# Attention pipeline of a fused block: the shifted stages placed in whole slots, or four steps ahead of them

## The edit

Everything from the shifted scores on (shifted scores, exponentials, masks, values, outputs and their copies) stands four steps earlier against the scores: a group's shifted scores begin at step 7 of the slot that follows its scores, not at step 0 of the one after. The matmul of the maxima and its copy move from step 5 to step 4. The transposes of y and the output projection move four steps up as well. No operation is added, dropped or resized.

```diff
@@ -81,7 +81,10 @@
 S_BANKS, P_BANKS = 4, 2
 VALUES_AT = [3, 5, 7, 9]
 OUTPUTS_AT, HEADS_AT = 2, 3
-MAXIMA_AT = 5
+MAXIMA_AT = 4
+
+
+AHEAD = 4
 
 
 SUMS_AT, STATS_AT, AGGR_AT, DEVIATION_AT = (1, 5), [(2, 0), (2, 2), (2, 4), (2, 6)], (2, 8), (3, 9)
@@ -96,8 +99,8 @@
 MIDDLE_AT = [(pos + 1, 6) for pos in range(TILES)]
 LOW_AT = [(pos + 1, 7) for pos in range(TILES)]
 
-Y_AT = [(3, 5), (3, 7)]
-PROJ_AT = [(3, 9), (3, 10)]
+Y_AT = [(3, 1), (3, 3)]
+PROJ_AT = [(3, 5), (3, 6)]
 
 
 
@@ -113,6 +116,10 @@
 JOBS = {}
 for name, places in (("x", X_AT), ("qkv", PROJECT_AT), ("v", V_AT), ("y", Y_AT), ("proj", PROJ_AT)):
     JOBS.update({step: (name, j) for j, step in enumerate(places)})
+
+
+def ahead(slot, i):
+    return divmod(UNITS_S * slot + i + AHEAD, UNITS_S)
 
 
 def live(b, g):
@@ -664,6 +671,7 @@
 
                 def iteration(b):
                     for slot, i in STEPS:
+                        s, u = ahead(slot, i)
                         key = JOBS.get((slot, i))
                         if key and present(key[0], b):
                             job(b, key)
@@ -671,12 +679,12 @@
                             scores(b, slot, i)
                         if i == MAXIMA_AT and live(b, slot - 1):
                             maxima(*group(b, slot - 1))
-                        if i == OUTPUTS_AT and live(b, slot - 4):
-                            outputs(*group(b, slot - 4))
-                        if i < UNITS_P and live(b, slot - 2):
-                            shifted(*group(b, slot - 2), i)
-                        if i in VALUES_AT and live(b, slot - 3):
-                            values(*group(b, slot - 3), VALUES_AT.index(i))
+                        if u == OUTPUTS_AT and live(b, s - 4):
+                            outputs(*group(b, s - 4))
+                        if u < UNITS_P and live(b, s - 2):
+                            shifted(*group(b, s - 2), u)
+                        if u in VALUES_AT and live(b, s - 3):
+                            values(*group(b, s - 3), VALUES_AT.index(u))
 
                 pe.wait_ge(h_done, PRIMED + HT * B)
                 pe.wait_ge(const_b, 3)
@@ -974,8 +983,8 @@
                             read_job(b, key)
                         if i == UNITS_S - 1 and present("s", b):
                             split_max(b, slot)
-                        if i == HEADS_AT and live(b, slot - 4):
-                            heads_out(b - 1, slot)
+                        if u == HEADS_AT and live(b, s - 4):
+                            heads_out(b + (s - 4) // KV, s % KV)
                         if present("x", b + 1):
                             n, c = b + B + 2, (b + 2) % B
                             if (slot, i) == SUMS_AT:
@@ -1150,8 +1159,9 @@
 
                 def iteration(b):
                     for slot, i in STEPS:
-                        if i == 0 and live(b, slot - 4):
-                            copy_outputs(b - 1, slot)
+                        s, u = ahead(slot, i)
+                        if u == 0 and live(b, s - 4):
+                            copy_outputs(b + (s - 4) // KV, s % KV)
                         key = JOBS.get((slot, i))
                         if key and present(key[0], b):
                             read_job(b, key)
@@ -1160,8 +1170,8 @@
                                 high_q(b + 1, HIGH_AT.index((slot, i)))
                             if (slot, i) in MIDDLE_AT:
                                 middle_q(b + 1, MIDDLE_AT.index((slot, i)))
-                        if i < UNITS_P and live(b, slot - 2):
-                            exps(b + (slot - 2) // KV, (slot - 2) % KV, i)
+                        if u < UNITS_P and live(b, s - 2):
+                            exps(b + (s - 2) // KV, (s - 2) % KV, u)
                         if i == MAXIMA_AT and live(b, slot - 1):
                             copy_max(b + (slot - 1) // KV, (slot - 1) % KV)
 
@@ -1312,19 +1322,20 @@
 
                 def iteration(b):
                     for slot, i in STEPS:
+                        s, u = ahead(slot, i)
                         if i == 0 and live(b, slot - 1):
                             take_values(b + (slot - 1) // KV, (slot - 1) % KV)
-                        if live(b, slot - 2):
-                            at = KV * b + slot - 2
+                        if live(b, s - 2):
+                            at = KV * b + s - 2
                             exps = UNITS_P * at
-                            if i == 4:
+                            if u == 4:
                                 wait_exp(exps + 4)
                                 mask(at, 0, 4, 0, 512)
-                            if i == 8:
+                            if u == 8:
                                 wait_exp(exps + 8)
                                 mask(at, 4, 4, 0, 512)
                                 mask(at, 4, 4, 384, 512)
-                            if i == 10:
+                            if u == 10:
                                 wait_exp(exps + 10)
                                 mask(at, 8, 4, 0, 256)
                         if present("qkv", b):
```

## The computation

```python
x = x + 0.5 * ffn(layernorm(x))
q, k = rope(heads(layernorm(x) @ Wq)), rope(heads(layernorm(x) @ Wk))   # 16 and 4 heads of 16
v = heads(layernorm(x) @ Wv)                                            # 4 heads of 16
scores = where(causal, q @ k.T / 4, finfo.min)
x = x + (softmax(scores) @ v) @ Wproj
x = x + 0.5 * ffn(layernorm(x))

def ffn(x):
    return (silu(x @ Wg.T) * (x @ Wu.T)) @ Wd.T     # hidden 704, W = (w_int - 128) * scale
```

## The kernel as it stood

| | |
|---|---|
| time, median of 3 (lowest to highest) | 435.19 us (434.69 to 435.38) |
| the profiled execution: time, span | 435.16 us, 433.4 us |
| PE busy | 362.6 us (84%) |
| DVE busy | 291.3 us (67%) |
| ACT busy | 213.8 us (49%) |
| POOL busy | 198.8 us (46%) |
| mean granted PE clock | 0.939 |
| from `mT` DMA issue to landing, median | 1.8 us |

### Its profile

One profiled execution on the slowest core, in us unless ns is written; L12 is line 12 of the kernel. 1 busy time (PEld: TensorE's weight loads), 2 busy tenths in 40 slices (PEclk: granted clock), 3 DMA queues, 4 the chain that ended last, 5 costly groups with the idle time before them and its releaser, 6 DMA issues. The chain is left out here.

```text
span 433.4 us, 6889 instructions
## 1 busy us (share of the span) xinstructions
PE 362.6 (84%) x2409; PEld 244.4 (56%) x2409; DVE 291.3 (67%) x586; ACT 213.8 (49%) x379; POOL 198.8 (46%) x240
## 2 busy tenths in 40 slices
PE   1599699979758786989889898899998569999992
PEld 1478587868535332545454454554552458878772
DVE  3959377938768795698776987787841326769532
ACT  2344244534412465566645676466757225455440
POOL 1515445363852666167742677322223016354342
PEclk9889989998959698899998999999999989999996
DMA  8800000021463344115341053411000000101011
GB/s 248 267 0 2 3 0 2 0 51 24 142 186 97 106 128 126 34 52 171 99 146 35 31 171 100 147 37 39 4 2 1 0 3 2 48 1 48 1 48 48
DMA packets 24306, 28.77 MB, mean 66 GB/s; under 512 B 5072, under 2 KB 20432, under 8 KB 24272
## 3 DMA queue, kind: packets, MB, share of 16 engines
q1 hardware_dynamic: 24272, 28.33, 21.9%
HBM read 13.44 MB, written 11.53 MB: 58 GB/s over the span
## 5 line engine op out<-in xcount | busy, mean ns | idle before, releaser
L919 DVE TENSOR_REDUCE mneg<-bank 128x1 f32<-128x384 f32 (+3 forms) x176 | 106.7, 636 | 37.2 <-PE bank L609 36.6
L1135 ACT ACTIVATE pT<-bank 128x512 f32<-128x512 f32 x160 | 90.5, 595 | 47.5 <-PE bank L633 47.1
L1253 POOL TENSOR_TENSOR hl<-hf,hh 128x512 fp32r<-128x512 f32 (+1 forms) x48 | 62.4, 1304 | 100.2 <-ACT hh L1074 100.1
L414 PE MATMUL bank<-xh,guh 128*128 128x512 f32 x176 | 73.0, 415 | 7.9 <-issue 7.9
L1301 POOL TENSOR_SCALAR_AFFINE_SELECT pT<-pT 128x512 f32<-128x512 f32 x64 | 39.8, 638 | 78.1 <-ACT pT L1135 78.0
L604 PE MATMUL bank<-kst,qst 96*128 96x128 bf16 (+3 forms) x256 | 65.8, 316 | 11.7 <-DMA qst<-expand 5.8
L1066 ACT ACTIVATE sg<-bank,s_gu 128x512 f32<-128x512 f32 (+1 forms) x48 | 33.1, 689 | 82.3 <-PE bank L416 73.4
L416 PE MATMUL bank<-xl,guh 128*128 128x512 f32 x176 | 71.7, 407 | 0.0
L633 PE MATMUL bank<-qst,kst 99*128 99x512 bf16 (+3 forms) x256 | 62.6, 309 | 6.8 <-ACT pT L1135 3.6
L414 PE MATMUL bank<-dh,hh 128*128 128x256 f32 (+1 forms) x192 | 51.4, 297 | 12.1 <-POOL hl L1253 11.5
L802 DVE SCALAR_TENSOR_TENSOR hf<-bank,s_gu,sg 128x512 f32<-128x512 f32 (+1 forms) x48 | 35.6, 746 | 37.6 <-PE bank L416 23.3
(11 more groups left out here) (127 smaller groups left out, 534.3 us busy)
## 6 DMA issues: line engine op xcount, KB each, us to landing
qst<-expand SPq DMA_DIRECT2D x16, 384.0 KB, 4.1
expand<-parts SPq DMA_DIRECT2D x12, 384.0 KB, 3.1
q_swap<-q_raw SPq DMA_DIRECT2D x24, 128.0 KB, 2.4
expand<-parts SPq DMA_DIRECT2D x12, 256.0 KB, 3.3
out_dram<-X SPq DMA_DIRECT2D x4, 512.0 KB, 2.9
X<-L_attn_x_dram SPq DMA_DIRECT2D x1, 1536.0 KB, 9.5
expand<-parts SPq DMA_DIRECT2D x12, 128.0 KB, 3.2
kst<-expand SPq DMA_DIRECT2D x4, 384.0 KB, 3.7
```

The source lines that it names most:

```text
L414: pe.matmul(acc, ah, bh, start=start, stop=False, skip_group_check=check)
L919: dve.tensor_reduce(mneg[:, g % 2, heads[0]:heads[-1] + 1, j], acc[:, 0:keys * len(heads)].rearrange("p (a k) -> p a k", k=keys), AX.X, AL ...
L1135: act.activation(pT[:, g % 2, i, :], p_bank[w % P_BANKS][:, :], ACT.Exp, scale=float(HD) ** -0.5).then_inc(exp_done, 1)
L1253: pool.tensor_tensor(hl[0:rows, i, :], hf[0:rows, i % 2, :], hh[0:rows, i, :].bitcast(F32), ALU.subtract).then_inc(hl_done, 1)
```

## Forecast, written ahead of the run

It took PE to bound the kernel, busy 149.90 of 165 us from 155 to 320 us. Stalls of 19, about 3 and about 4 us made 26 us, less 10 us of relief: +16 us, 451 us, range 438 to 461.

## On the chip

The edit cost 6.2% of the run time.

The changed kernel takes 462.13 us (median of 9 runs, 458.32 to 465.75) against 434.27 us for the kernel before in the same comparisons (median of 10): ratio 1.062, 95% interval 1.058 to 1.066. That is 27.9 us slower. The ratio is taken over the fast executions alone, so it differs a little from that of the two medians. The profiled execution took 460.71 us with a span of 459.0 us, against a span of 433.4 us before.

What follows compares the result with a forecast made beforehand.

Steps and rivals of the forecast that it cites:

- The deadline and the stall's length: Middle slots: maxima take 4.5 us to reach qst, PE crosses the three steps left in 2.1 us, so it stalls 2.4 us.
- eight such stalls: Eight slots after the first with no projection in these steps: PE stalls 2.4 us in each, 19 us.
- slots that stall less: Slots with a projection or an x transpose in these steps: smaller stalls, about 3 us together.
- the first group: Its shifted scores can't start before 145.85 us, and three steps of scores now wait behind them: about 4 us.
- The relief: Taken off the 26 us: 10 us, as stalls let DVE and ACT catch up and query loads are released earlier.
- The drain: End of the kernel: it hangs on the same chain from the last maxima, so four steps' lead gains nothing.
- The way to faster: Maxima arrive in time, no stall left, four steps leave the drain: about 4 us, 431 us; chance of faster 0.12.

## Afterwards

### Why the prediction was right about the stall and too small in its size

**What it said.** It forecast slower, 451 us with a range of 438 to 461. The time is 462.13 us, so the direction was right and the time lies outside the range: +27.9 us where +16 us had been forecast.

**The main cause.** The change leaves three pipeline steps between the matmul that turns a group's row maxima around and the shifted scores that need them in `qst`. The matmul, ACT's copy and the three DMAs take 4.2 us in a middle slot and PE crosses the three steps in 1.8 us, so PE, which runs in order, stands still in 11 of 16 groups: 31.3 us of waits instead of 2.8. The lower clock behind most of these stalls adds 10.4 us of busy time. With the shifted scores made not to read the maxima's rows, in otherwise the same order, the kernel took 429.6 us, and the kernel before with the same edit 433.1 us; with the maxima moved up by two steps it took 437.8 us with 11.6 us of waits, and moved back by one it took 474.9 us with 42.5 us.

**The deadline and the stall's length.** The prediction put 4.5 us for the chain and 2.1 us for PE's three steps, hence 2.4 us per stall in a slot without a projection. Measured were 4.23, 1.84 and 2.40 us in the middle slot; both inputs were a little high and the difference was right. It counted eight such stalls, 19 us; these eight are 21.3 us, as the second group's is 3.87 us. With about 3 us for slots that stall less and 4 us for the first group it had 26 us in all, against 28.5 us more wait measured: 20.8 us in the eight slots (21.3 less the 0.5 us that one of them waited before), 2.0 us in one slot that stalls less, 3.6 us in the first group (4.90 against 1.31 us), and 2.1 us in the last, which the sum had at nothing. The first group's shifted scores could start no earlier than 145.85 us, it said; they started at 144.57 us, as the maxima's matmul had itself moved up by a step (138.39 against 139.88 us).

**The relief.** It took off 10 us because stalls let DVE and ACT catch up and query loads come earlier. PE's other waits fell from 30.1 to 18.1 us, by 12.0 us. The size held, the reason only in part. With the maxima's rows unread, and so without the stalls, PE waited 0.2 us for the row maxima on DVE, as in the changed kernel, against 4.6 us before: 4.4 of the 12.0 us come from the new order and not from the stalls. The exponentials, for which PE waited 6.1 us in that run and never in the changed kernel, are the part that the stalls hide.

**The step that failed.** The sum held only idle time, and took every matmul at its old duration. Behind eight of the eleven stalls PE was granted 1.2 GHz instead of 2.4 GHz: from one group's maxima to the next, PE was busy 13.59 us for what took 10.62 us in the same order with the maxima's rows unread. Over the kernel the same matmuls took 10.4 us longer than before, at a mean granted clock of 0.906 instead of 0.939. The three terms together, 28.5 - 12.0 + 10.4 = 26.9 us, stand against 25.6 us between the two spans; without the last they make 16.5 us, close to the forecast's 16. With the stalls filled by 115 matmuls that nobody reads, and the maxima just as late, the kernel took 448.5 us instead of 462.1 at a mean granted clock of 0.954 instead of 0.906. The Trainium skill, "TensorE: Matmul & The Clock Gate", section "HAM oscillation — how this bites in real kernels", describes a kernel in which a DMA wait in every tile throttles PE again each time, so that the transition is paid over and over. The trace here agrees in part: a fall to half the clock followed eight stalls, with a mean of 0.79 from the maxima of the middle slot's group to the next against 1.00 before, and behind three stalls, of 2.41, 1.99 and 2.42 us, there was none.

**The drain.** The prediction said that the lead gains nothing at the end, since the last group hangs on the same chain. From the start of the last group's shifted scores to the end of the kernel it was 108.2 us against 106.4 us, so nothing was gained. The last group waited 3.10 us for its rows, against 1.00 us before.

**The way to faster.** It named 431 us for the case that no stall is left. With the wait taken away the kernel took 429.6 us, against 433.1 us for the same edit without the lead, so the figure was near the time with that wait gone, by 3.5 us of gain from the lead itself. The condition failed. In a middle slot ACT did copy the maxima sooner, 0.96 us after their matmul began instead of 1.47 us, but PE went on only 2.98 us after the first DMA's issue. Even with these 0.5 us gained a stall of 2.40 us was left.

### What to carry to other kernels

Before work in a software pipeline is moved closer to its producer, follow the longest chain between them through every engine and DMA (here 4.2 us) and lay it beside the time in which the in-order consumer crosses the steps that are left; the difference is paid in every group where no other work stands in those steps. To that add the matmuls that run at the lower clock behind such stalls: they were 10.4 us of the loss here, and filling the stalls won back 13.7 us. If the lead is wanted, the producer has to move as far as the consumer: two steps more for the maxima bought back 24 us.

### What the runs showed of the hardware that had not been expected

- A stall of PE can cost more behind it than in it: 2.40 us idle were followed by 2.97 us of longer matmuls before the next group's maxima. Stalls of nearly one length differ in this: behind 2.40 and 2.87 us PE had 1.2 GHz at once; behind 2.47 and 2.48 us (to 215.44 and 273.49 us) the first matmul still took 0.39 us, and the clock fell within the next 4 us (a mean of 0.57); behind 2.41 and 2.42 us (to 172.67 and 326.51 us) it stayed at full speed. What decides between them was not tested.
- Work of no use can make a kernel faster: 26.6 us of added matmuls took 13.7 us off, and left the granted clock at 0.954 to 0.962 over four executions, against 0.929 to 0.955 over seven of the kernel before in the same comparison.
- Three DMAs of 4 KB on one queue take 3.0 us from the first issue to the point where PE goes on (254.43 to 257.41), with a median of 1.7 us from issue to landing of one (1.6 to 2.6 us). In the changed kernel, where ACT and DVE are idle more often, these 3 us were the same as before (324.00 to 327.01 us for the last group).
